# Key selection in sixteen pieces, twelve gather buffers, and expert slots in groups of two

**Trace summary.** One profiled execution on the slowest core, in us unless ns is written; L12 is line 12 of the kernel. 1 busy time (PEld: TensorE's weight loads), 2 busy tenths in 40 slices (PEclk: granted clock), 3 DMA queues, 4 the chain that ended last, 5 costly groups with the idle time before them and its releaser, 6 DMA issues.

```text
span 3568.9 us, 38997 instructions; the slowest of 8 cores (3532.5 to 3568.9 us)
## 1 busy us (share of the span) xinstructions
PE 1718.4 (48%) x12144; PEld 954.6 (27%) x12144; DVE 1569.3 (44%) x3519; ACT 1845.4 (52%) x3372; POOL 1024.7 (29%) x1041
## 2 busy tenths in 40 slices
PE   4555444644535355454545535354454545545323
PEld 3332222322323133222322323232222323322100
DVE  1344445353454535445353453535445353444523
ACT  1265464644736455464645646455474745646433
POOL 0023232323323233232323323232322332323332
PEclk9676675767667677676867767677766767767655
DMA  9199998999999999898999999899998989999999
GB/s 182 27 167 168 153 169 144 172 159 164 169 154 170 150 174 170 156 168 153 171 154 173 169 159 168 149 176 174 154 169 158 169 151 176 174 152 169 160 170 167
DMA packets 157453, 573.64 MB, mean 161 GB/s; under 512 B 17856, under 2 KB 19904, under 8 KB 155584
## 3 DMA queue, kind: packets, MB, share of 16 engines
q0 software_dynamic: 149328, 550.57, 93.8%
q1 hardware_dynamic: 7920, 20.59, 1.8%
HBM read 1113.20 MB, written 8.39 MB: 314 GB/s over the span
## 4 chain that ended last, share of the span: by engine, by line
DMA 47%; DVE 17%; PE 14%; issue 12%; ACT 6%; POOL 3%; DVEq 1%; another core or an unknown queue 0%; ACTq 0%; POOLq 0%; SPq 0%
DMA gb<-expd,fi 46%; PE psU L287 7%; POOL gb L731 3%; DVE idx L666 3%; DVE gb L575 3%; ACT gb L479 3%; DVE val L662 2%; PE psA L261 2%; PE psA L435 2%; DVE diag L589 2%; PE psA L343 1%; DVE pk L685 1%; DMA relf<-reld 1%; DVE seli L708 1%; ACT L491 1%
## 5 line engine op out<-in xcount | busy, mean ns | idle before, releaser
L479 ACT ACTIVATE gb<-gb 128x1024 bf16<-128x1024 bf16 x1024 | 1079.5, 1054 | 1411.9 <-DVE gb L575 1393.0
L731 POOL DMA_INDIRECT gb<-expd,fi x1024 | 1017.4, 994 | 2521.1 <-PE psU L287 2145.4
L575 DVE TENSOR_TENSOR gb<-gb,xn 128x1024 bf16<-128x1024 bf16 x1024 | 705.4, 692 | 1613.5 <-DMA gb<-expd,fi 1592.8
L287 PE MATMUL psU<-gb,diag 128*128 128x512 bf16 x2048 | 720.1, 515 | 797.5 <-DVE diag L589 796.1
L287 PEld LDWEIGHTS psU<-gb,diag 128*128 128x128 bf16 x2048 | 234.8, 122 | 1205.4 <-issue 1128.1
L406 PE MATMUL psT<-ident,att 128*128 128x128 bf16 x768 | 86.5, 268 | 246.8 <-ACT att L470 170.3
L589 DVE TENSOR_TENSOR diag<-ident,hw 128x512 bf16<-128x512 bf16 x256 | 177.6, 694 | 42.8 <-DVE hw L580 39.3
L479 ACT ACTIVATION_READ_ACCUMULATOR gb<-gb 128x1 f32 x1024 | 192.1, 188 | 0.0
L261 PE MATMUL psA<-xT,wk 128*128 128x128 bf16 x1152 | 99.6, 266 | 108.1 <-ACT xT L470 108.1
L406 PEld LDWEIGHTS psT<-ident,att 128*128 128x128 bf16 x768 | 64.6, 121 | 288.2 <-issue 287.4
L343 PE MATMUL psA<-qe,picks 128*128 128x448 bf16 (+1 forms) x256 | 85.9, 466 | 111.2 <-ACT qe L470 111.2
(11 more groups left out here) (103 smaller groups left out, 2371.5 us busy)
## 6 DMA issues: line engine op xcount, KB each, us to landing
gb<-expd,fi POOLq DMA_INDIRECT x1024
xr<-xh SPq DMA_DIRECT2D x18, 512.0 KB, 10.4
out<-xr SPq DMA_DIRECT2D x16, 512.0 KB, 9.3
wp<-wpd POOLq DMA_DIRECT2D x4, 1024.0 KB, 77.8
wk<-wkd POOLq DMA_DIRECT2D x2, 1024.0 KB, 16.0
wv<-wvd POOLq DMA_DIRECT2D x2, 1024.0 KB, 29.7
wq<-wqd POOLq DMA_DIRECT2D x2, 1024.0 KB, 43.6
wo<-wod POOLq DMA_DIRECT2D x2, 1024.0 KB, 57.0
```

Of the source, the lines that this page charges most:

```text
L287: m = e.matmul(psU[:, 512 * half:512 * (half + 1)], diag[:, 128 * (s % (2 * GS)):128 * (s % (2 * GS) + 1)], gb[:, 2048 * b + 1024 + 512 * ...
L479: e.activation(out=gd, in_=gd, func=AF.Copy, accum_out=hid[:, k:k + 1]).then_inc(*hid_ok.up((t, k)))
L575: e.tensor_tensor(out=gd, in0=gd, in1=xn[:, D * (t % 2):D * (t % 2 + 1)], op=AO.mult).then_inc(*dot_ok.up((t, k)))
L731: e.indirect_dma_start(out=gb[:, 2048 * b:2048 * (b + 1)], out_offset=None, in_=expd[:, :], in_offset=IndirectOffsetOnAxis(ap=fi[:, 64 * ( ...
```

**Timings so far.**

| what | value |
|---|---|
| median of 3 runs | 3572.71 us |
| profiled execution, its own time | 3570.59 us |
| its span, slowest core (all cores: 3532.5 to 3568.9) | 3568.9 us |
| TensorE matmul busy | 1718.4 us (48%) |
| VectorE busy | 1569.3 us (44%) |
| ScalarE busy | 1845.4 us (52%) |
| GpSimd busy | 1024.7 us (29%) |
| gathers' queue (q0) | 550.57 MB written, 93.8% of 16 engines' span |
| direct loads and stores (q1) | 20.59 MB, 1.8% |
| chain that ended last | DMA `gb` 46% of the span |

**Computes.**

```python
# attention over the last 256 keys, 16 heads, then its output projection
x = x + attention(layernorm(x))
# expert layer: 8 heads, 2 x 256 keys of 128, 65,536 experts of 2 x 1024 float32
xn = rmsnorm(layernorm(x), norm_w)
q = (xn @ w_q.T).reshape(b, t, H, 2, DK)
sim1 = einsum('bthd,hkd->bthk', q[..., 0, :], keys[:, :, 0, :])
sim2 = einsum('bthd,hkd->bthk', q[..., 1, :], keys[:, :, 1, :])
s1, i1 = top_k(sim1, 8)
s2, i2 = top_k(sim2, 8)
all_idx = (i1[..., :, None] * 256 + i2[..., None, :]).reshape(b, t, H, 64)
all_sc = (s1[..., :, None] + s2[..., None, :]).reshape(b, t, H, 64)
fs, pk = top_k(all_sc, 8)
fi = take_along_axis(all_idx, pk)             # 8 heads x 8 = 64 experts of each row
wd, wu = expert_down[fi], expert_up[fi]
hidden = gelu(einsum('btd,bthkd->bthk', xn, wd)) * relu(fs)
x = x + einsum('bthk,bthkd->btd', hidden, wu)
```

**Patch.** The ring of gather buffers grows from nine to twelve (`NG`), the slots of a group fall from four to two (`GS`), and the program is built with `dynamic_dma_scratch_size=4096`. The selection is cut into eight `top` pieces (one head each), four `best` and four `fi` pieces (two heads each), placed after slots 50 to 63; its scratch tiles are halved, and `fi` is complete for 16 slots at a time in place of 32. TensorE's key products and one projection (`P3`) move to other steps. Below is the core of the diff; the tiles `fs` to `seli`, and the widths of the operations in `fi`, are halved in the same manner as `pair`.

```diff
-NG = 9
-GS = 4
+NG = 12
+GS = 2
...
-    nc = bass.Bass("TRN2", target_bir_lowering=False)
+    nc = bass.Bass("TRN2", target_bir_lowering=False, dynamic_dma_scratch_size=4096)
...
-    pair = sb("pair", [128, 4 * 64], F32)
+    pair = sb("pair", [128, 2 * 64], F32)
...
-             46: ["P0"], 47: ["P1"], 48: ["P2"], 49: ["P3"],
-             50: ["sim0"], 51: ["sim1"], 52: ["sim2"], 53: ["sim3"]}
+             46: ["P0"], 47: ["P1"], 48: ["P2"], 49: ["sim0"], 50: ["P3"],
+             52: ["sim1"], 54: ["sim2"], 57: ["sim3"]}
     ACT_AT = {0: ["rs0"], 3: ["xT"], 6: ["K"], 8: ["Q"], 11: ["qE"], 14: ["sh"], 17: ["bi"],
-              39: ["aoT"], 42: ["rs1"], 45: ["xnT"], 48: ["P0"], 50: ["P1"]}
+              39: ["aoT"], 42: ["rs1"], 45: ["xnT"], 48: ["P0"], 51: ["P1"]}
     DVE_AT = {0: ["ln"], 1: ["xln"], 10: ["V"], 17: ["bi"], 29: ["av0"], 37: ["av1"], 42: ["h1"], 43: ["xn"],
-              51: ["top0"], 52: ["top1"], 53: ["fi0", "top2"], 54: ["top3"], 55: ["fi1"]}
+              50: ["top0"], 51: ["top1"], 52: ["best0"], 53: ["fi0"], 54: ["top2"], 55: ["top3"],
+             56: ["best1", "top4"], 57: ["fi1"], 58: ["top5"], 59: ["best2"], 60: ["fi2"],
+             61: ["top6"], 62: ["top7"], 63: ["best3", "fi3"]}
...
-                leave(top_ok.at((t, i)), "BA"[i % 2])
+                leave(top_ok.at((t, 2 * i + 1)), "BA"[i % 2])
...
-                if k % GS == 0 and q >= 0:
+                if k % GS == 0 and q >= 0 and not (t == NQT and k >= GS):
...
-            elif what in ("top0", "top1", "top2", "top3"):
-                i = int(what[3])
-                src = [psB, psA][i % 2]
-                w.wait_ge(*sim_ok.at((t, i)))
-                for z in range(4):
-                    o = 4 * i + z
-                    m = e.max(out=val[:, 8 * o:8 * o + 8], in_=src[:, 256 * z:256 * (z + 1)])
+            elif what[0:3] == "top":
+                h = int(what[3])
+                src = [psB, psA][h // 2 % 2]
+                w.wait_ge(*sim_ok.at((t, h // 2)))
+                for side in range(2):
+                    o, c0 = 2 * h + side, 512 * (h % 2) + 256 * side
+                    m = e.max(out=val[:, 8 * o:8 * o + 8], in_=src[:, c0:c0 + 256])
                 done(m)
-                for z in range(4):
-                    o = 4 * i + z
+                for side in range(2):
+                    o, c0 = 2 * h + side, 512 * (h % 2) + 256 * side
                     m = e.max_index(out=idx[:, 8 * o:8 * o + 8], in_max=val[:, 8 * o:8 * o + 8],
-                                    in_values=src[:, 256 * z:256 * (z + 1)])
-                m.then_inc(*top_ok.up((t, i)))
+                                    in_values=src[:, c0:c0 + 256])
+                m.then_inc(*top_ok.up((t, h)))
                 w.wait_ge(*top_ok.now())
-            elif what in ("fi0", "fi1"):
-                i = int(what[2])
-                q = t - 2
-                o0 = 64 * i
-                v4 = val[:, o0:o0 + 64].rearrange("p (h s a) -> p h s a", s=2, a=8)
-                f4 = idf[:, o0:o0 + 64].rearrange("p (h s a) -> p h s a", s=2, a=8)
-                e.tensor_copy(idf[:, o0:o0 + 64], idx[:, o0:o0 + 64])
+            elif what[0:4] == "best":
+                i = int(what[4])
+                v4 = val[:, 32 * i:32 * i + 32].rearrange("p (h s a) -> p h s a", s=2, a=8)
+                e.tensor_copy(idf[:, 32 * i:32 * i + 32], idx[:, 32 * i:32 * i + 32])
                 done(e.tensor_tensor(
                     out=pair.rearrange("p (h a b) -> p h a b", a=8, b=8),
-                    in0=v4[:, :, 0, :].unsqueeze(3).to_broadcast([128, 4, 8, 8]),
-                    in1=v4[:, :, 1, :].unsqueeze(2).to_broadcast([128, 4, 8, 8]), op=AO.add))
-                for h in range(4):
+                    in0=v4[:, :, 0, :].unsqueeze(3).to_broadcast([128, 2, 8, 8]),
+                    in1=v4[:, :, 1, :].unsqueeze(2).to_broadcast([128, 2, 8, 8]), op=AO.add))
+                for h in range(2):
                     m = e.max(out=fs[:, 8 * h:8 * h + 8], in_=pair[:, 64 * h:64 * (h + 1)])
                 done(m)
-                for h in range(4):
+                for h in range(2):
                     m = e.max_index(out=pk[:, 8 * h:8 * h + 8], in_max=fs[:, 8 * h:8 * h + 8],
                                     in_values=pair[:, 64 * h:64 * (h + 1)])
                 done(m)
+            elif what[0:2] == "fi":
+                i = int(what[2])
+                q = t - 2
+                wo0 = 64 * (q % 2) + 16 * i
+                f4 = idf[:, 32 * i:32 * i + 32].rearrange("p (h s a) -> p h s a", s=2, a=8)
...
-                w.wait_ge(*fi_ok.at((q, s // 32)))
+                w.wait_ge(*fi_ok.at((q, s // 16)))
```

More of the change, by code:

```diff
@@ L121, in build_core_program @@
     idf = sb("idf", [128, 16 * 8], F32)
-    pair = sb("pair", [128, 4 * 64], F32)
[L123 to L129, removed]
+    pair = sb("pair", [128, 2 * 64], F32)
+    fs = sb("fs", [128, 16], F32)
+    pk = sb("pk", [128, 16], U32)
+    pa = sb("pa", [128, 16], U32)
+    pb = sb("pb", [128, 16], U32)
+    hot = sb("hot", [128, 128], F32)
+    hob = sb("hob", [128, 128], F32)
+    seli = sb("seli", [128, 32], F32)
     fi = sb("fi", [128, 2 * 64], I32)
@@ L691, in vector @@
                                 op0=AO.bitwise_and)
-                wo0 = 64 * (q % 2) + 32 * i
-                done(e.tensor_scalar(out=wall[:, wo0:wo0 + 32], in0=fs[:, :], scalar1=0.0,
+                done(e.tensor_scalar(out=wall[:, wo0:wo0 + 16], in0=fs[:, :], scalar1=0.0,
                                      scalar2=None, op0=AO.max))
-                eight = iota8[:, :].unsqueeze(1).to_broadcast([128, 32, 8])
+                eight = iota8[:, :].unsqueeze(1).to_broadcast([128, 16, 8])
                 for hot_, at_ in ((hot, pa), (hob, pb)):
                     m = e.tensor_tensor(out=hot_.rearrange("p (c a) -> p c a", a=8),
-                                        in0=at_[:, :].unsqueeze(2).to_broadcast([128, 32, 8]),
+                                        in0=at_[:, :].unsqueeze(2).to_broadcast([128, 16, 8]),
                                         in1=eight, op=AO.is_equal)
@@ L703, in vector @@
                     m = e.tensor_tensor(out=h4, in0=h4,
-                                        in1=f4[:, :, z, :].unsqueeze(2).to_broadcast([128, 4, 8, 8]),
+                                        in1=f4[:, :, z, :].unsqueeze(2).to_broadcast([128, 2, 8, 8]),
                                         op=AO.mult)
@@ L707, in vector @@
                 for z, hot_ in ((0, hot), (1, hob)):
-                    m = e.reduce_sum(out=seli[:, 32 * z:32 * (z + 1)],
+                    m = e.reduce_sum(out=seli[:, 16 * z:16 * (z + 1)],
                                      in_=hot_.rearrange("p (c a) -> p c a", a=8), axis=AX.X)
                 done(m)
-                e.scalar_tensor_tensor(out=fi[:, wo0:wo0 + 32], in0=seli[:, 0:32], scalar=256.0,
-                                       in1=seli[:, 32:64], op0=AO.mult,
+                e.scalar_tensor_tensor(out=fi[:, wo0:wo0 + 16], in0=seli[:, 0:16], scalar=256.0,
+                                       in1=seli[:, 16:32], op0=AO.mult,
                                        op1=AO.add).then_inc(*fi_ok.up((q, i)))
```

**Forecast.** Gathers bound the kernel, about 3260 us for 1024. Of 160 us idle DMA time, 135 us was to be recovered, plus a few us at start and end, with ScalarE's added work mostly covered: 3440 us, range 3400 to 3540.

**Outcome.** Change in run time: -3.7%.

The kernel with the change takes 3439.50 us, the median of 4 runs (3438.80 to 3442.22), against 3570.11 us before in the same comparison: the ratio is 0.9628, with a 95% interval of 0.9593 to 0.9663. That is 131 us less.

The account below looks back on a forecast made before the run.

Parts of the forecast that it names:

- The bound: Gathers, whole kernel: 0.54 MB and 3.2 us a slot, about 3260 us for 1024; nothing in the change lowers it.
- The first term that was off: DMA idle time around the selection: 10.7 us a block, 160 us over 15 blocks; 80 to 90%, 135 us, recovered.
- The second term: Gathers outstanding before a release: four before, nine after, some 29 us of transfers, more than VectorE should fall behind.
- ScalarE's new work: Mostly in the attention: 16 more Gelus and about 8 more table loads a block, 13.5 us, covered by the deeper queue.
- strongest case for the other side: ScalarE's 13.5 us a block delay buffer releases, 216 us against 135 won, about 3650 us; slower by over 1%: 0.06.
- few us: In the attention, ScalarE falls a few us behind, which the deeper queue should cover.

**Why the prediction was right in its sum, and which terms were off.**

**The main cause.** The gathers bound the kernel, and what the change removes is idle time of the DMA engines during the key selection. Before, VectorE did the selection in a burst of about 30 us and built the diagonals of a finished group only behind it, so that TensorE could not use up the group's buffers and few came free. GpSimd stood still for 20.8 us in the selection looked at, and the DMA share fell to 0.07 in the worst 10 us, after 1.03 in the 10 us before them. After, no such hole is left, and the share in the stretch from 400 to 3200 us rises from 0.98 to 1.03. It was shown by taking each remedy alone: with the selection in pieces (and the key products moved with it) and nothing else the time was 0.9711 of before (0.9626 to 0.9796), with twelve buffers and nothing else 0.9651 (0.9615 to 0.9687), and with the whole change on the same chip as the latter 0.9622 (0.9591 to 0.9652).

**The forecast** was 3440 us, range 3400 to 3540, faster by over 1% with a chance of 0.86. Measured: 3439.50 us.

**The bound.** The prediction held that nothing in the change lowers the 3.2 us of a gather, and that is so. From the first gather's issue to the last one's landing there are 1024 of them. The gathers' line before and after, with the first and last start in us:

```profile
L731 POOL DMA_INDIRECT gb<-expd,fi x1024: 934/938/1462, 170.0 to 3546.2; - x171
```

```profile
L734 POOL DMA_INDIRECT gb<-expd,fi x1024: 934/938/1457, 165.2 to 3402.5; - x171
```

The end of the chain of waits, before and after (start, length, what; the line after the gather is the first that uses the last buffer):

```profile
3546.20 11.12 DMA gb<-expd,fi
3557.41 0.70 DVE gb L575
```

```profile
3402.52 25.18 DMA gb<-expd,fi
...
3427.78 0.70 DVE gb L577
```

Before, it is 170.0 to 3557.3 us, that is 3387.3; after, 165.2 to 3427.7, that is 3262.5, or 3.19 us a gather. The difference is 124.8 us. The first gather starts 4.8 us sooner, since two heads are ready before four would be, and the end is 2.0 us shorter. 124.8 + 4.8 + 2.0 = 131.6 us, the whole difference of the spans.

**The first term that was off: how much of the idle time comes back.** The prediction put the loss at 10.7 us a block, 160 us in all, and took 80 to 90% of it, 135 us, as recovered. The loss was right. Between the first gather's issue and the last landing the DMA packets took 3321 us before and 3359 us after, summed and divided by the 16 engines. At the share of 1.03 that full stretches show, this fills 3224 of 3387.3 us before and 3262 of 3262.5 us after, so 163 us were idle before and 1 us after: not 85% but practically all came back, 162 us. But the gathers themselves became longer: by the queue's share of the span the packets took 0.938 x 3568.9 = 3348 us before and 0.985 x 3437.3 = 3386 us after, for the same 550.57 MB. At a share of 1.03 these 38 us are 37 us of time, and 162 - 37 = 125 us, the 124.8 us measured. The same was seen on one chip between the groups of two alone and the whole change, 0.954 x 3497.3 = 3336 us and 0.981 x 3433.1 = 3368 us. So the size was right by luck, by two errors that cancelled: more idle time came back, and 1% was given back in the transfers.

Why the transfers became longer stays open, but the trace shows where. Over all eight cores the packets of 4,096 bytes took 395 ns on average before and 400 ns after. While GpSimd issued the gathers of slots 16 to 47 of a block it was 399 and 401 ns, in the slots around the selection (48 to 63 and 0 to 15) 391 and 399 ns. So it is no slowdown of every transfer: the packets were shorter near the hole, and that has gone with the hole. In the attention the rate did not fall, as 52 us of it show, before and then after (the last two columns are the DMA share and GB/s):

```profile
1100.00:1152.00 52.00, 27.55 (x195) 14.90 (x194) 22.91 (x35) 42.96 (x85) 16.59 (x16) 0.73 1.03 168
```

```profile
1048.00:1100.00 52.00, 21.82 (x161) 11.86 (x164) 20.50 (x38) 43.73 (x79) 12.28 (x13) 0.69 1.03 170
```

The Trainium skill, "DMA: Bandwidth & Descriptors", in its section "Measured (HBM→SBUF, 128 partitions, SWDGE, issued from GpSimd)", says that two cores that both stream from one memory domain get about half each, some 358 GB/s. Here the gathers read float32 and write bf16, so that their 550.57 MB written are 1101 MB read, in 3262.5 us about 337 GB/s a core on all eight cores; no run shows which limit binds.

**The second term: the depth.** The prediction reckoned that four gathers are outstanding when buffers are released before, and nine after, some 29 us. Counted in the trace (issued and not yet landed, just before the first gather of a release, in 13 blocks of one core each), before it was three at the majority of releases (138 of 208) and none at 13 of them, one in every block: the release of the buffer of slot 52, for the gather of slot 61, in the midst of the selection. This is the hole. In the repeat of the whole change the median was eight and 53 of 416 releases had nine; the least was four, when the buffers of slots 28 and 32 came free, the end of the attention. So the depth was a little smaller than reckoned, and about half of it, where ScalarE is late, but it was never used up.

**Why the parts do not add up.** With twelve buffers alone the lowest share in the selection looked at was 0.93, and 0.64 in a later block; with groups of two alone, whose added depth is smaller, it fell to 0.58 in the same selection, with a time of 0.9789 of before (0.9747 to 0.9831). The remedies do not add up: 3.5% from the ring alone, 2.1% from the pairs alone and, on another chip, 2.9% from the pieces alone make 3.8% together, since each removes the same idle time. Pieces and pairs on top of the twelve buffers were worth 10.6 us (3445.08 to 3434.49); the first gather starts 5.5 us sooner in the profiled executions (170.8 to 165.3 us), and the rest may be the dips that the ring alone left; that was not tested.

**ScalarE's new work.** The prediction counted 16 more Gelus and 8 more table loads a block, 13.5 us, mostly in the attention, and said that the deeper queue would cover it. Its strongest case for the other side was that this work cannot be hidden and holds up the release of buffers in every block, 216 us, which gave 3650 us. The counts were exact (256 to 512, and 120 more loads in 15 blocks). ScalarE in the attention of one block after; columns: start, length, engine, line, operation:

```profile
1074.23 1.28 ACT L531 ACT_TABLE_LOAD   x1
1075.53 0.58 ACT L531 ACTIVATE att<-psA,nmax 128x384 bf16<-128x384 f32 x1
1076.01 0.19 ACT L531 ACTIVATION_READ_ACCUMULATOR att<-psA,nmax 128x1 f32 x1
1076.10 0.57 ACT L531 ACTIVATE att<-psA,nmax 128x384 bf16<-128x384 f32 x1
1076.56 0.20 ACT L531 ACTIVATION_READ_ACCUMULATOR att<-psA,nmax 128x1 f32 x1
1076.65 1.05 ACT L481 ACTIVATE gb<-gb 128x1024 bf16<-128x1024 bf16 x1
1077.60 0.20 ACT L481 ACTIVATION_READ_ACCUMULATOR gb<-gb 128x1 f32 x1
1077.93 1.28 ACT L488 ACT_TABLE_LOAD   x1
1079.22 0.20 ACT L488 ACTIVATE act<-hid 128x2 f32<-128x2 f32 x1
1079.44 1.28 ACT L531 ACT_TABLE_LOAD   x1
1080.74 0.58 ACT L531 ACTIVATE att<-psB,nmax 128x384 bf16<-128x384 f32 x1
...
1089.19 1.28 ACT L531 ACT_TABLE_LOAD   x1
```

Within 6 us it loads Exp's table, Gelu's, and Exp's again (1074.23, 1077.93, 1079.44). One round of four slots takes from 1074.23 to 1089.19 us, 14.96 us or 3.74 a slot, where the gathers need 3.19; over the four rounds of the attention that adds up to about 9 us (an estimate), more than the "few us" that were forecast. The landings bear it out: in the repeat of the whole change VectorE took a gather up 0.1 us after its landing in the quiet slots, and 6.9 to 8.7 us after it at worst in each block's attention. Meanwhile the DMA share stayed at 1.03 (1048 to 1100 us, shown above), since the gathers already issued keep the DMA engines busy. With less depth the mechanism of that case does show, but small: with nine buffers and groups of two alone the share fell to 0.89 at the end of one attention (930 to 940 us), and the kernel was still faster than before. The load and what follows it cost 1.29 us (1077.93 to Gelu at 1079.22); the Trainium skill, "ScalarE: Activation LUTs", section "What ACT_TABLE_LOAD costs", gives 1283 ns for the load and about 1380 ns more for a drain. The trace agrees with the first (1283 ns is the mean of the loads) and shows nothing of the second, since the next function starts 0.02 us or less behind the load.

**What to carry to other kernels.**

When a queue of transfers is the bound, look for the stretches in which it is not full and not at the engines' mean busy shares: 0.98 in place of 1.03 was 3.7% of the time here. Such a hole can be closed by cutting the burst that delays the release of buffers or by enough depth to bridge it (outstanding transfers times the time of one, against the length of the burst); here one of the two was nearly enough, and the second added little. Count the outstanding transfers in the trace and do not take them from the number of buffers alone: here they were eight for nine reckoned, and four where another engine was late. Work that is added to other engines, here 11% more on ScalarE, cost nothing that shows as long as their lag, 9 us, stayed below that depth; with less depth it cost a little.

**What the runs showed of the hardware.**

The same gathers took 1% more DMA time (3348 to 3386 us) once no pauses were left between them; the packets outside the slots around the selection took the same time within half a per cent (399 and 401 ns). A switch of ScalarE's table cost 1.29 us each time, with the next function 0.02 us or less behind the load. The smaller descriptor memory showed no harm with twelve buffers: with it and the larger ring alone the kernel took 3445.08 us for 3570.79; no run has the larger ring without it.
